# The rows of the first layer norm made on ScalarE instead of VectorE, in the front of a decoder layer

## The edit

VectorE no longer makes the rows `(x - mean) * rstd`, four instructions of 128x256 for each block. In one instruction on 128x4 it makes `minus_mean = -mean * rstd`, and ScalarE makes the rows as `Identity(x * rstd + minus_mean)`, with scale and bias given per partition, four instructions for each block. On ScalarE the rows of block 0 stand ahead of the first `take`, those of block 1 behind it, those of blocks 2 and 3 between the cuts of the first and of the second piece of the block two before. The norm of block `tb + 2` on VectorE stood at the end of block `tb`; the small instruction now stands between its two `turn_by_angle` calls.

```diff
+    minus_mean = sb("minus_mean", [P, TILES])
...
+    mean_scaled = sem("mean_scaled")
...
-            def norm(tb):
-
+            def scale_mean(tb):
+
+                tiles = slice(tb * TPB, (tb + 1) * TPB)
                 dve.wait_ge(rstd_done, tb + 1)
-                for k in range(TPB):
-                    t = tb * TPB + k
-                    nc.vector.tensor_scalar(xn[:, t, :], x[:, t, :], mv[:, t, 0:1], rstd[:, t:t + 1],
-                                            ALU.subtract, ALU.mult).then_inc(xn_ready, 1)
+                nc.vector.scalar_tensor_tensor(out=minus_mean[:, tiles], in0=mv[:, tiles, 0], scalar=-1.0,
+                                               in1=rstd[:, tiles], op0=ALU.mult, op1=ALU.mult)\
+                    .then_inc(mean_scaled, 1)
...
             measure(1)
-            norm(0)
+            scale_mean(0)
             for tb in range(NB):
                 if tb + 2 < NB:
                     dve.wait_ge(x_loaded[tb + 2], 16)
                     measure(tb + 2)
                 if tb == 0:
-                    norm(1)
+                    scale_mean(1)
                 dve.wait_ge(rope_loaded[tb], 32)
                 turn_by_angle(tb, 0)
                 if tb:
                     last_piece(tb - 1)
+                if tb + 2 < NB:
+                    scale_mean(tb + 2)
                 turn_by_angle(tb, 1)
                 remainder(tb)
-                if tb + 2 < NB:
-                    norm(tb + 2)
...
+            def norm(tb):
+                act.wait_ge(mean_scaled, tb + 1)
+                for k in range(TPB):
+                    t = tb * TPB + k
+                    nc.scalar.activation(xn[:, t, :], x[:, t, :], ACT.Identity, scale=rstd[:, t:t + 1],
+                                         bias=minus_mean[:, t:t + 1]).then_inc(xn_ready, 1)
+
+            norm(0)
             take(0)
+            norm(1)
             latent(0)
             for tb in range(NB):
...
                 cut(tb, 0, 2)
                 cut(tb, 0, 3)
+                if tb + 2 < NB:
+                    norm(tb + 2)
                 for u in range(4):
                     cut(tb, 1, u)
```

## The computation

```
def _layernorm(x, axis=-1, eps=1e-05):
    m = jnp.mean(x, axis=axis, keepdims=True)
    v = jnp.var(x, axis=axis, keepdims=True)
    return (x - m) / jnp.sqrt(v + eps)

# in _L0_attn_ref(x, wq, w_down, wk_up, wv_up, wo), x being the normed rows
q = (x @ wq).reshape(B, T, H, D)
lat = x @ w_down
k = (lat @ wk_up).reshape(B, T, H, D)
v = (lat @ wv_up).reshape(B, T, H, D)
q = _apply_rope(q, cos, sin)
k = _apply_rope(k, cos, sin)
scores = jnp.einsum('bqhd,bkhd->bhqk', q, k) * scale
...
x = x + _L0_attn_ref(_layernorm(x, axis=-1), ...)
x = x + _L0_xattn_ref(_layernorm(x, axis=-1), ...)
x = x + _L0_ffn_ref(_layernorm(x, axis=-1), ...)
```

## Baseline

| | |
|---|---|
| median of 3 runs | 808.34 us (804.41 to 808.61) |
| the profiled execution, its span | 803.3 us |
| PE busy (TensorE matmuls) | 745.3 us, 93% |
| DVE busy (VectorE) | 619.4 us, 77% |
| ACT busy (ScalarE) | 427.0 us, 53% |
| POOL busy (GpSimd) | 150.2 us, 19% |

### One profiled run, no edit

The page is one execution under the profiler, slowest core; times in us unless marked ns, Lnnn a source line. Parts: engine busy times, 40 slices in busy tenths (PEclk is TensorE's granted clock), DMA queues, the critical chain, the costliest instruction groups (busy, mean ns, idle before and its releaser), DMA issues. The chain is left out here.

```text
span 803.3 us, 12189 instructions
## 1 busy us (share of the span) xinstructions
PE 745.3 (93%) x4329; PEld 397.5 (49%) x4329; DVE 619.4 (77%) x1107; ACT 427.0 (53%) x879; POOL 150.2 (19%) x171
## 2 busy tenths in 40 slices
PE   8874797999999999999999997989999999999997
PEld 5431232333223333223333332258767999999986
DVE  4899687888998889999888863036754788888886
ACT  1552363676567776656777775951233333333353
POOL 2564000000000000000000000002314455555520
PEclk9986698899999999999999998999999999999999
DMA  7797331020000000000090000030001222222103
GB/s 207 197 284 214 65 106 40 2 67 27 27 2 1 1 2 1 1 1 1 5 301 1 1 1 2 1 112 4 1 1 42 83 82 82 82 82 82 41 1 105
DMA packets 27152, 47.32 MB, mean 59 GB/s; under 512 B 6112, under 2 KB 23008, under 8 KB 26336
## 3 DMA queue, kind: packets, MB, share of 16 engines
q1 hardware_dynamic: 25184, 43.94, 18.3%
q10 hardware_dynamic: 1920, 2.75, 1.2%
HBM read 38.16 MB, written 8.39 MB: 58 GB/s over the span
## 5 line engine op out<-in xcount | busy, mean ns | idle before, releaser
L496 DVE TENSOR_REDUCE part_max<-psum 128x1 f32<-128x512 f32 (+3 forms) x560 | 341.5, 669 | 54.8 <-PE psum L682 49.7
L601 ACT ACTIVATE probs<-psum 128x512 f32<-128x512 f32 (+3 forms) x640 | 293.7, 540 | 155.2 <-PE psum L707 154.2
L682 PE MATMUL psum<-k_stack,q_stack 96*128 96x512 bf16 (+4 forms) x640 | 214.8, 364 | 18.6 <-DVE psum L482 11.3
L707 PE MATMUL psum<-q_stack,k_stack 98*128 98x512 bf16 (+4 forms) x640 | 202.3, 357 | 13.2 <-DMA q_stack<-shift 11.5
L719 PE MATMUL psum<-probs,v_all 128*17 128x512 f32 (+3 forms) x1280 | 149.3, 539 | 0.3
L682 PEld LDWEIGHTS psum<-k_stack,q_stack 96*128 96x128 bf16 (+1 forms) x640 | 60.1, 99 | 171.6 <-DVE part_max L496 121.1
L707 PEld LDWEIGHTS psum<-q_stack,k_stack 98*128 98x128 bf16 (+1 forms) x640 | 60.9, 99 | 94.4 <-ACT probs L601 39.2
L890 POOL MEMSET eps<- 128x4 f32 x1 | 0.1, 102 | 459.2 <-POOLq L283 459.2
L1503 PE MATMUL psum<-ctx_part,qc_part 128*128 128x402 f32 x384 | 77.2, 350 | 1.8 <-PEq L875 1.8
L1579 PE MATMUL psum<-v_parts,p_part 128*128 128x512 f32 (+3 forms) x416 | 77.3, 342 | 0.0
L1503 PEld LDWEIGHTS psum<-ctx_part,qc_part 128*128 128x128 f32 x384 | 69.6, 189 | 3.3 <-issue 2.6
(11 more groups left out here) (146 smaller groups left out, 681.0 us busy)
## 6 DMA issues: line engine op xcount, KB each, us to landing
mask<-in_mask SPq DMA_DIRECT2D x16, 800.5 KB, 4.4
pieces<-k_stack SPq DMA_DIRECT2D x24, 256.0 KB, 4.7
q_stack<-pieces SPq DMA_DIRECT2D x24, 256.0 KB, 4.2
k_stack<-pieces SPq DMA_DIRECT2D x24, 256.0 KB, 4.5
x_sb<-in_x SPq DMA_DIRECT2D x4, 512.0 KB, 8.9
out<-x_sb SPq DMA_DIRECT2D x8, 256.0 KB, 2.2
q_stack<-in_ctxT SPq DMA_DIRECT2D x1, 1601.0 KB, 11.0
probs<-in_cos ACTq DMA_DIRECT2D x4, 256.0 KB
```

Of the source, the lines that this page charges most:

```text
L496: nc.vector.tensor_reduce(part_max[:, h:h + m, r, c:c + 1], src, axis=AX_X, op=ALU.max).then_inc(m_read, 1)
L601: nc.scalar.activation(probs[:, s % 2, h, col:BLK], s_bank[h][:, col:BLK], ACT.Exp, scale=ATTN_SCALE).then_inc(exp_done, 1)
L682: last = nc.tensor.matmul(out, q_stack[b][0:rows, g * G + h, r * P:(r + 1) * P], k_stack[c][0:rows, g * G + h, 0:keys], start=True, stop=True)
L707: nc.tensor.matmul(s_bank[h][:, col:BLK], k_stack[s // TPB][0:rows, g * G + h, (s % TPB) * P:(s % TPB + 1) * P], q_stack[b][0:rows, g * G ...
```

## On the chip

Change in run time: +0.53%.

The changed kernel takes 811.12 us (median of 8 runs, 808.12 to 812.76) against 807.60 us (median of 8, 804.41 to 808.61) for the kernel before: 1.0053 times as long, 95% interval 1.0034 to 1.0072, 3.5 us slower by the medians and 4.3 us by the ratio. The profiled execution has a span of 808.7 us against 803.3. Medians and ratios leave out one run of 1366.33 us (block 0 alone on ScalarE) and one of 1258.18 us (the kernel before), which fell into a slow state of the chip.

What follows compares the result with a forecast made beforehand. The prediction took VectorE to bound the front until its last memset. Its terms, 6.1 - 2.3 - 0.5 - 0.3 = 3.0 us saved, led to a forecast of 805.3 us, range 802.0 to 809.0.

Steps and rivals of the forecast that it cites:

- VectorE bounds the front and its last memset sets the end: Front: VectorE busy almost without gap from about 20 us; TensorE idle 11.31 us until its memset, starting self-attention at 74.66.
- nothing gives the gain back: After the front: the 3.0 us gain stays, since the stacks' loads move along with the pieces and self-attention keeps its length.
- VectorE would lose 6.1 us of work: VectorE in the front: two groups of four row instructions, 3.05 and 3.04 us, leave the stretch that moves self-attention's start.
- the 0.3 us allowed: VectorE in the front: cost set against the gain for the small bias instructions, 0.3 us.
- the first copy moves by 2.3 us: Beginning: ScalarE's rows start at 14.4 us, four take about 1.2; first copy out of PSUM moves from 14.39 to 16.7.
- the second cuts pushed back would cost 0.5 us: ScalarE: rows of blocks 2 and 3 push the second cuts by 1.2 us each; 0.5 us allowed for resulting waits.
- it could end slower, near 812.5 us: Beginning: longer TensorE idleness lowers its clock, or late second cuts make VectorE wait beyond its saving; about 812.5 us, slower 0.10.

## Review

### Why the prediction was wrong

**The main cause.** The change put the rows of block 0 on ScalarE, which was not free: it issued DMA loads until 12.98 us, then loaded its table for 1.28 us, and began the rows at 14.27 us, where VectorE had begun them at 10.63. The first store of the cut pieces was issued at 31.56 us, against 28.65 in the changed kernel with block 0 alone put back on VectorE. The later stores stand in the same queue behind loads that wait until the earlier pieces have landed, so the delay stayed in the transfers; from 60 to 80 us the DMA engines were busy for a share of 1.04 after the change and 0.72 before, with no room to catch up. It had grown to 4.2 us when the last store landed, by 81.14 us against 76.95. Behind it in the same queue stand four loads of constant rows, and behind these the small shift rows that the first score products need; the products began at 93.60 us against 89.17. The putting back brought 811.12 us down to 804.09. Moving the constant rows away from in front of the shift rows, with nothing else changed, brought it to 805.39 (the same move in the kernel before brought nothing, 807.89 us and a ratio of 1.0011), and ending ScalarE's issues ahead of the table load at 5.98 us instead of 12.98, with the whole change kept, to 804.02. Block 0 alone on ScalarE cost 0.67% by itself.

Across the traces the chain of transfers keeps its length. From the first store to the landing of the last one it took 48.0 to 49.6 us in the six kernels that keep the loads of constant rows in front, 49.4 before and 49.6 after. From the issue of the first of these loads to the products it took 12.1 to 12.5 us in all six, though the shift rows were issued at anything from 2.9 to 7.7 us after that load. With the constant rows moved away the products began 3.1 us after the shift rows' issue in both kernels. So in these profiled executions the transfers set the start of the products, in the kernel before as well.

**That VectorE bounds the front and its last memset sets the end: this step failed.** The forecast followed TensorE's idle time of 11.31 us back to VectorE's memset and stopped there. After the change TensorE was freed at 74.50 us instead of 74.66, 0.16 us earlier where 3.0 were forecast, and the kernel was still slower. Two chains run to the first score products behind the shift rows, one over VectorE and one over the DMA queue. The sign was already in the trace of before: those products waited 1.35 us for the shift rows, which took 4.1 us to land where 1.7 is the usual time. The trace's answers on the shift rows' DMA, before and after:

```profile
DMA to landing us min/median/max: 1.7/1.7/4.1
```

```profile
DMA to landing us min/median/max: 1.6/1.7/8.9
```

The Trainium skill, page "DMA: Bandwidth & Descriptors", section "Two DMAs through the same engine are not ordered", says that in one queue of one DMA engine descriptors start in order; the 8.9 us of a 4 KB transfer behind four loads of 96 KB agree with it.

**That nothing gives the gain back, as the loads "move along with the pieces": this step failed.** Pieces that are made sooner do not land sooner when the queue in front of them is late. From the first store to its memset VectorE took 42.4 us after the change and 47.0 before, but from the first store to the last landing it took 49.6 us and 49.4. Between 75 and 80 us the DMA share was 0.41 before and 1.09 after.

**That VectorE would lose 6.1 us of work: right,** but the four biases cost more than the 0.3 us allowed: the one of block 2 took 0.27 us and the one of block 3 took 1.23. What is left of 6.1 us is 4.6, and by this VectorE's way from the first store to its memset became shorter. The first store came 4.45 us later (31.56 against 27.11), which takes it up. The gain of VectorE is worth little while the transfers are late. With block 0 back on VectorE and blocks 1 to 3 on ScalarE, VectorE's memset came at 71.06 us, 4.9 us before that of the kernel before with only the constant rows moved (75.96, an execution with similarly slow products at its beginning). The time fell by 0.30% against before, 2.4 us, with an interval of 0.09 to 0.50%.

**That the first copy moves by 2.3 us: the size was off, and one term of it by far.** It moved by 2.76 us, from 14.39 to 17.15, and 1.7 us more of delay came behind it, from slower products at the beginning (next point but one). The four instructions that make a block's rows took 2.07 us, not 1.2: the price was taken from instructions of the same size that read PSUM and have no operand per partition for scale and bias. The group in the changed kernel (line, operation, shapes, count, busy us, mean ns, idle before):

```profile
L583 ACT ACTIVATE attn<-x_sb,minus_mean,rstd 128x256 f32<-128x256 f32 x16 | 8.3, 589 | 0.0
```

The Trainium skill, page "ScalarE: Activation LUTs", section "What ACT_TABLE_LOAD costs", gives 280 ns and 0.833 ns for each column with one such operand, 93 ns more for a second one, and an overlap of 93 ns between neighbours. An estimate by it is 586 ns for one instruction and 2.07 us for four, and the trace agrees with both.

**That the second cuts pushed back would cost 0.5 us: too small, and put in the wrong place.** The four first stores took 6.21 us to be issued instead of 4.24. With the rows of blocks 2 and 3 behind the second cuts, the kernel took 808.18 us, some 3 us under the changed one, though VectorE then ended later (78.36 us). The traces put this cost on the transfers; on VectorE, where the forecast had it, none of it can be seen, since 6.1 us less the two biases' 1.5 are already the 4.6 us found. The size is not well known, as the interval touches the kernel before.

**That it could end slower, near 812.5 us, by a lower clock of TensorE at the beginning together with VectorE waiting for more than it saves: the time came near this, but half of the reason did not come.** VectorE saved more than it waited for, 42.4 us against 47.0 from the first store to its memset. The clock did fall, though not as an effect of the change alone; the last section has the rows. It fell in all four profiled executions in which block 0 waited for ScalarE's issues, and in two of the other four. So it widens the gap of the two profiled executions and can be a part of the loss in the medians, of a size that no run separates. It is not the main cause: with block 0 back on VectorE the clock fell too, and that very execution took 803.27 us. How the 2.9 us at the first store grew to 4.2 at the last landing was not isolated.

### What to carry to other kernels

When one engine waits for another at the end of a stage, follow each further input of the next stage too, above all small DMAs that queue behind large ones; here a wait of 1.35 us for a 4 KB transfer was the sign of a second chain that was the longer one already. Before work is moved to an engine with much idle time, look where its queue stands at that moment: here DMA issues and a table load held ScalarE until 14.27 us, for work of 2.07 us that began at 10.98 us once half of the angle tables' issues came later. Price an instruction from one with the same kinds of operands, not only of the same size.

### What the runs showed of the hardware

The granted clock of TensorE at the beginning differed between executions of the same instructions. In the kernel before, TensorE's first eight products of 128x512 took 3.67 us after 1.76 us of idleness:

```profile
15.63 3.67 PE L640 MATMUL psum<-k_stack,out_t 128*128 128x512 f32 x8 [1.76 <-ACT k_stack L552]
```

With block 0 back on VectorE, where TensorE's work ahead happened to end a microsecond earlier, the same eight took 5.24 us after 2.80 us of idleness, and 5.37 us after 2.76 in the kernel before with only the constant rows moved. In the changed kernel they took 5.37 us, after idle times of 3.18 and 0.83 us, with a granted clock of 0.60 and 0.54 in two stretches of 2 us:

```profile
16.49 1.06 PE L642 MATMUL psum<-ident,attn 128*128 128x128 f32 x8 [3.18 <-ACT attn L583]
18.38 5.37 PE L653 MATMUL psum<-k_stack,out_t 128*128 128x512 f32 x8 [0.83 <-ACT k_stack L554]
```

```profile
18.00:20.00 2.00, 1.62 (x2) 0.80 (x3) 0.00 (x0) 2.00 (x5) 0.00 (x0) 0.60 0.54 136
20.00:22.00 2.00, 2.00 (x4) 0.81 (x3) 0.00 (x0) 0.19 (x1) 0.00 (x0) 0.54 0.52 119
```

0.50 is the lower level, 1.2 GHz. In the three other kernels in which block 0 waited behind ScalarE's issues, TensorE was idle for 3.4 to 4.2 us in front of its transposes, and the eight took 5.18 to 5.81 us. With ScalarE freed early it was idle for 1.01 and 0.83 us, and they took 3.67 us. A difference of 1.7 us between two single traces, at a place that the change touches, was thus partly the luck of one execution. That shows only because two kernels with the beginning of before had the slow form too (5.24 and 5.37 us).
